# Thirteen unused matmuls on TensorE between the gate's softmax and the gather of tokens

## The edit

Nine matmuls are issued behind the first transpose and four behind the second. All take the high part of the normed tokens as both operands, 128 columns of weights and 512 columns of data, and write the same PSUM bank, which nobody reads before it is next overwritten. Ahead of the nine stands a wait for those tokens.

```diff
             nc.tensor.transpose(pv[0:B * E, 0:T], gsm[:, 3], ident[:]).then_inc(pt_g, 1)
+            def keep_busy(n):
+
+                for i in range(n):
+                    mm(po[:, 1], norm_hi[:, 0, 0:P], norm_hi[:, 1], start=True, stop=True, skip_group_check=True)
+
+            pe.wait_ge(norm_hi_ok, B)
+            keep_busy(9)
             pe.wait_ge(slot_ok, 1)
             nc.tensor.transpose(pk[:, 0:B * E], chosen[:, 2], ident[0:B * E, 0:B * E]).then_inc(slot_mm, 1)
 
+            keep_busy(4)
             pe.wait_ge(onehot_ok, 1)
             pe.wait_ge(norm_lo_ok, B)
             for c in range(8):
```

## What the kernel has to compute

```python
x = x + xattn(_layernorm(x), ctx_1024, bias, mask, ...)
x = x + attn(_layernorm(x), ...)
# experts, on the layer norm of x:
scores = jnp.einsum('ntd,de->nte', x, gate_w)
probs = jnp.transpose(jax.nn.softmax(scores, axis=-1), (0, 2, 1))
g, m = jax.lax.top_k(probs, k)                  # k = 32 of 128 tokens
xin = jax.vmap(lambda xb, mb: xb[mb])(x, m)
h = jax.nn.gelu(jnp.einsum('nekd,edf->nekf', xin, w1))
h = jnp.einsum('nekf,efd->nekd', h, w2)
out = jnp.zeros((n * t, d)).at[flat_idx].add((g[..., None] * h).reshape(-1, d))
```

## The kernel as it stood

| | |
|---|---|
| time, median of 3 runs | 496.81 us (496.67 to 500.01) |
| profiled execution, its own time | 499.95 us |
| its span in the trace | 498.2 us |
| PE busy | 439.1 us (88%) |
| PEld busy | 361.4 us (73%) |
| DVE busy | 377.1 us (76%) |
| ACT busy | 288.4 us (58%) |
| PE over the span, in 40 slices | `0798999999996489997897399999999999999993` |
| PEclk over the span, in 40 slices | `9999999999999589998998599999999999999998` |

### Profiler output for the unedited kernel

One profiled execution on the slowest core, in us unless ns is written; L12 is line 12 of the kernel. 1 busy time (PEld: TensorE's weight loads), 2 busy tenths in 40 slices (PEclk: granted clock), 3 DMA queues, 4 the chain that ended last, 5 costly groups with the idle time before them and its releaser, 6 DMA issues. The chain is left out here.

```text
span 498.2 us, 9477 instructions
## 1 busy us (share of the span) xinstructions
PE 439.1 (88%) x3262; PEld 361.4 (73%) x3262; DVE 377.1 (76%) x495; ACT 288.4 (58%) x594; POOL 85.6 (17%) x87
## 2 busy tenths in 40 slices
PE   0798999999996489997897399999999999999993
PEld 0687888888885377886775378787878787878782
DVE  4679766777777857655697779989898989898963
ACT  0445666666664331356514068787878787878752
POOL 4000000000003201000004214040404040404000
PEclk9999999999999589998998599999999999999998
DMA  6980000000000192231000019999998989898102
GB/s 222 319 313 22 23 23 21 21 21 21 21 21 0 35 349 81 86 108 62 3 2 0 1 52 391 387 387 387 378 374 308 369 305 359 309 369 302 42 0 84
DMA packets 42908, 81.95 MB, mean 164 GB/s; under 512 B 2952, under 2 KB 3080, under 8 KB 42888
## 3 DMA queue, kind: packets, MB, share of 16 engines
q1 hardware_dynamic: 39576, 76.16, 42.8%
q10 hardware_dynamic: 3312, 5.52, 3.2%
HBM read 80.58 MB, written 1.10 MB: 164 GB/s over the span
## 5 line engine op out<-in xcount | busy, mean ns | idle before, releaser
L1010 DVE TENSOR_TENSOR w_lo<-att_w,w_hi 128x2048 fp32r<-128x2048 f32 x60 | 137.8, 2306 | 22.7 <-ACT w_hi L573 22.7
L573 ACT CAST w_hi<-att_w 128x2048 fp32r<-128x2048 f32 x60 | 115.1, 1918 | 15.4 <-PE po L1345 15.4
L422 ACT ACTIVATE big_a<-ps,negm 128x128 f32<-128x128 f32 x176 | 62.2, 402 | 30.1 <-DVE negm L746 30.1
L1345 PE MATMUL po<-w_hi,ht_hi 128*128 128x512 f32 x128 | 51.9, 406 | 0.0
L1345 PE MATMUL po<-w_hi,ht_lo 128*128 128x512 f32 x128 | 50.6, 395 | 0.0
L1345 PE MATMUL po<-w_lo,ht_hi 128*128 128x512 f32 x128 | 50.6, 395 | 0.0
L1055 PE MATMUL pk<-ctx_s,att_w 128*128 128x128 f32 x352 | 42.2, 279 | 0.6 <-DMA ctx_s<-in_ctx_t 0.6
L422 ACT ACTIVATION_READ_ACCUMULATOR big_a<-ps,negm 128x1 f32 x176 | 42.7, 243 | 0.0
L1055 PEld LDWEIGHTS pk<-ctx_s,att_w 128*128 128x128 f32 x352 | 40.1, 192 | 2.9 <-issue 1.8
L743 DVE TENSOR_REDUCE mc<-ps 128x8 f32<-128x1024 f32 x22 | 26.8, 1220 | 13.2 <-PE ps L1122 13.2
L1345 PEld LDWEIGHTS po<-w_hi,ht_lo 128*128 128x128 f32 x128 | 24.1, 188 | 5.7
(11 more groups left out here) (274 smaller groups left out, 980.1 us busy)
## 6 DMA issues: line engine op xcount, KB each, us to landing
att_w<-in_w SPq DMA_DIRECT2D x64, 1024.0 KB, 6.8
ctx_s<-in_ctx_t SPq DMA_DIRECT2D x11, 256.0 KB, 2.5
x_s<-in_x SPq DMA_DIRECT2D x1, 1024.0 KB, 5.8
att_w<-in_wk SPq DMA_DIRECT2D x1, 1024.0 KB, 8.3
att_w<-in_wq SPq DMA_DIRECT2D x1, 1024.0 KB, 10.7
att_w<-in_wv SPq DMA_DIRECT2D x1, 1024.0 KB, 6.9
att_w<-in_wo ACTq DMA_DIRECT2D x1, 1024.0 KB, 6.6
att_w<-in_sq ACTq DMA_DIRECT2D x1, 1024.0 KB, 10.2
```

Source lines behind the costliest of these rows:

```text
L422: ins = a.activation(big_a[:, h], ps[:, c, g * P:(g + 1) * P], ACT.Exp, bias=negm[:, h:h + 1], accum_out=sums[:, h:h + 1])
L573: a.copy(w_hi[:, i % SLOTS], att_w[:, i]).then_inc(hi_ok, 1)
L1010: v.tensor_tensor(w_lo[:, i % SLOTS], att_w[:, i], w_hi[:, i % SLOTS], ALU.subtract).then_inc(lo_ok, 1)
L1345: ins = mm(dst, l, r, start=start and i == 0, stop=i == len(terms) - 1, skip_group_check=True)
```

## On the chip

New time over old: 0.9971, so close to no change.

| | before | after |
|---|---|---|
| median of 22 runs each | 498.60 us | 497.16 us |
| lowest to highest | 496.51 to 500.01 us | 494.68 to 499.56 us |
| profiled execution, span | 498.2 us | 495.1 us |

The ratio is 0.9971, with a 95% interval of 0.9957 to 0.9984: 1.4 us faster, between 0.8 and 2.1 us. The median before is now that of 22 runs; that of the first three was 496.81 us.

A forecast was written before the change was run, and what follows sets the result against it. VectorE was taken to set the pace between softmax and gather, with the gather on the path; 496.8 - 2.0 (faster gather) + 0.1 (fillers) = 494.9 us, put at 495.0 us, with a range of 493.9 to 496.9 us.

The forecast's parts named there:

- the mechanism: Fillers in TensorE's idle time between softmax and gather raise its clock to 2.4 GHz before the gather, saving 2.0 us.
- The unused matmuls (the fillers) cost nothing: Nine in 4.40 us idle before the second transpose, four in 1.54 us before the gather; cost 0 to 0.2 us.
- What the earlier rise saves: At the gather: 32 matmuls at 2.4 GHz take 3.8 us plus first latency instead of 5.9 us; 2.0 us saved.
- The gain reaches the end: Behind the gather TensorE is busy all through the experts, so the 2.0 us gain reaches the end.
- the base of the sum: Whole kernel before the change, taken as 496.8 us, from which 2.0 us is subtracted and 0.1 us added.
- no gain at all: Clock stays 1.2 GHz until the gather has run as long as before, four overrun the one-hot by 0.2 us: 497.0 us.
- The idle time between the fillers may take the clock down again: Between softmax and gather: in part of the executions leftover idle time lowers the clock; likeliest median therefore 495.0, not 494.9 us.

## Review

### Why the mechanism was right and the predicted time was not

**The main cause.** The 32 gather matmuls run at 2.4 GHz instead of mostly at 1.2 GHz, because the unused matmuls raise TensorE's clock ahead of them and hold it up. From the first to the last start the gather took 5.61 and 5.19 us in two traces of the kernel before and 3.82 and 3.81 us in two of the change. From the first transpose to the first expert's matmul it was 14.65 and 14.23 us before, 12.78 and 12.77 us after: on average 1.67 us less, within the 0.8 to 2.1 us that the times give (498.60 us before, 497.16 us after, in 22 runs each). With the same thirteen matmuls cut to 8 columns the clock stayed at 0.50 up to 3.5 us into the gather, that stretch was 14.36 us, and the time was 1.0010 of that of the kernel before (0.9987 to 1.0032).

**The clock over all executions.** The mean granted clock of a whole execution was 0.962 to 0.967 in the 22 of the change, and 0.955 to 0.962 in 35 of the kernel before. In 12 more of the change it was 0.960 to 0.967. The ranges overlap at their ends, with medians of 0.9655 and 0.959 in the 22 and the 35, so the higher clock isn't a trait of the profiled execution alone. Stages ahead of the gate move this mean too, so it doesn't show that every gather ran at 2.4 GHz.

**The unused matmuls (the fillers) cost nothing: right.** The prediction gave them 0 to 0.2 us. In the two traces of the change TensorE still idled 1.14 and 0.83 us before the second transpose and 0.40 and 0.43 us before the gather, so VectorE still set both starts. The nine took 3.60 and 3.91 us, where 3.9 us was predicted; with the four left out, and the clock rising only as they ended, they took 4.11 us. The four cost nothing because the clock was at 2.4 GHz by then (1.21 us): alone, at 1.2 GHz, they took 2.08 us instead of the predicted 1.7 us and the gather started 0.24 us late.

**What the earlier rise saves: right in kind, a little high.** The prediction said 2.0 us, from one trace in which the rise came 4.1 us into the gather. In a second trace it came 3.2 us into it, and there the saving is only 1.46 us (14.23 - 12.77). The prediction took the dearer of these two executions; how often either occurs was not measured.

**The gain reaches the end: right.** From the first expert's matmul to the end of the span it was 207.99 and 207.97 us in two traces of the kernel before, 208.22 and 207.97 us in two of the change.

**The step that failed is the base of the sum**, 496.8 us, in "496.8 - 2.0 + 0.1 = 494.9 us". The 496.8 was the median of three runs of 496.67, 496.81 and 500.01 us, and over 22 runs the kernel before takes 498.60 us. The profiled execution's own 499.95 us had been there as a warning. With 498.6 the same sum gives 496.7 us, against 497.16 us measured. The likeliest time of 495.0 us was 2.2 us low, of which 1.8 us is the base and 0.4 us the gain (1.8 us forecast with it, 1.4 us measured), and the range of 493.9 to 496.9 us missed by 0.3 us. The range had to carry that spread and did not: the first transpose started anywhere from 273.13 to 275.56 us in seven traces whose code ahead of it was the same. The measured 497.16 us lies beside the 497.0 us that the prediction gave for no gain at all, with the clock staying low into the gather. That is a coincidence of the low base: the clock was at 2.4 GHz when the gather started in both traces of the change.

**The idle time between the fillers may take the clock down again: this did not happen in the two traces of the change, and is why it has two groups.** With the nine alone the clock rose at about 279.3 us, TensorE idled 0.63 us before the second transpose and 1.54 us behind it, and the clock fell 0.8 us into the gather; the stretch was 14.25 us and the time 0.9999 of that before. With the four alone it rose 3.9 us into the gather, and the stretch was 14.75 us. Neither half gained anything that could be measured, and the two together gained 1.4 us. The intervals of the halves reach down to 0.998, so a gain of 0.2% isn't excluded by the times; it is the traces that show the slow gather.

**Would more filling help?** With five more ahead of the first transpose the time from there to the first expert's matmul was 12.79 us, as with the change alone, and the gather already ran at 2.4 GHz from its start without them. Its time, 0.9987 of before (0.9964 to 1.0011), was too uncertain to tell.

### What to carry to other kernels

Where TensorE waits on a chain of another engine and burst work on the critical path follows, read the granted clock of the burst: if it is 0.50, unused matmuls in the idle time can be worth up to the part of the burst that runs at 1.2 GHz, minus the time of that part at 2.4 GHz. Here the gather took 5.61 and 5.19 us and then 3.82 us, and the kernel gained 1.4 us. In these runs they had to be wide (512 columns worked, 8 did not), to end before the real work was ready, and to cover the last pause as well as the first. A gain of that size is below the spread of a few runs, so compare the part of the timeline that changes in two traces of each kernel and take the base of a sum from many runs.

### What the runs showed of the hardware

In two falls of the clock that were looked at closely, no pause ahead was longer than 1.54 us. In the trace before, it fell at about 269.3 us (0.63 over the window from 269 to 270), within the second of two pauses with eight small matmuls between them:

```profile
267.60 1.06 PE L1288 MATMUL ps<-gate_s,qk 128*128 128x8 f32 x8 [1.25 <-ACT qk L530]
269.47 1.09 PE L1074 MATMUL pk<-ident,norm 128*128 128x128 f32 x4 [0.82 <-DVE norm L635]
```

With the nine unused matmuls alone it fell 0.8 us into the gather, after pauses of 0.63 and 1.54 us. The Trainium skill, "TensorE: Matmul & The Clock Gate", section "HAM oscillation — how this bites in real kernels", describes the fall for waits of several microseconds between bursts; here it fell with shorter pauses, and the measurement decides.

The moment of the change isn't tied to the program. Under the same gather the rise came 4.1 us after its start in one execution of the kernel before and 3.2 us in another. The Trainium skill, "TensorE: Matmul & The Clock Gate", section "What's actually happening", says that the monitor of activity runs freely and doesn't restart with the kernel; these two traces agree with it.

The clock also differs between executions far ahead of the gate. In the stage of self attention's scores, from 230 to 234 us, one execution of the kernel before had this window

```profile
230.00:234.00 4.00, 3.32 (x76) 3.02 (x80) 3.34 (x3) 2.57 (x3) 0.00 (x0) 0.71 0.00 0
```

and the kernel with five more matmuls, whose code up to there is the same, this one:

```profile
230.00:234.00 4.00, 2.92 (x82) 2.53 (x75) 3.75 (x4) 3.64 (x4) 0.00 (x0) 1.00 0.00 0
```

The clock fell in the one and not in the other, and the first transpose of the gate started 3.15 us apart. Over all eight traces, the two in which the clock stayed at 1.00 from 226 to 238 us reached that transpose first (272.41 and 273.13 us); the six in which it fell there reached it at 274.10 to 275.56 us. How much of the 3.15 us is this fall and how much the later return of the clock after the cross attention (0.50 against 0.69 from 170 to 176 us) was not measured apart.
